# Expert weights as the stationary operand, scores of four heads in one run, attended values in 256 columns

## The edit

The weights w1 and w3 of all experts lie side by side, each padded from 341 to 384 columns. ScalarE reads the tile's expert number into a register and copies that expert's 768 columns, scaled by norm2, into one of two buffers. TensorE then takes these as the stationary operand in pieces of 128 columns, and the transposed tokens move, so that the hidden values come out transposed; the three back transpositions and their copies are gone, and `down` follows one tile behind `up` instead of two. The scaling of all experts' w1 and w3 ahead of stage two is gone.
In stage one the scores of four heads are one step ahead of `hidden_2` (there were two steps of two heads around it), the attended values are computed in eight matmuls of 256 columns instead of sixteen of 128, and the output projection in eight matmuls on 64 partitions each, into two banks. The first of `hidden_1`'s two matmuls waits for x2 as well.

```diff
 HID = 341
-HID_CHUNKS = [(0, 128), (128, 128), (256, HID - 256)]
+HID_CHUNKS = -(-HID // 128)
...
         wv = sb("wv", [128, KV_HEADS * HEAD_DIM])
-        wo = sb("wo", [128, DIM])
+        wo = sb("wo", [128, HEADS // KV_HEADS, DIM])
         wr = sb("wr", [128, EXPERTS])
-        w1e = sb("w1e", [128, EXPERTS, HID])
-        w3e = sb("w3e", [128, EXPERTS, HID])
-        w2e = sb("w2e", [128, EXPERTS, 3, DIM])
+        w13e = sb("w13e", [128, EXPERTS, 2 * HID_WIDE])
+        w13 = sb("w13", [128, 2, 2 * HID_WIDE])
+        w2e = sb("w2e", [128, EXPERTS, HID_CHUNKS, DIM])
         minus_half = sb("minus_half", [128, PER_GROUP])
         ln_eps = sb("ln_eps", [128, PER_GROUP])
         rms_eps = sb("rms_eps", [128, PER_GROUP])
...
         tokT = sb("tokT", [128, 2, 128])
         expert_space = probsT[:].rearrange("p h n -> p (h n)")
-        act_g, hh = (expert_space[:, 2 * n * HID:2 * (n + 1) * HID].rearrange("p (u n) -> p u n", u=2)
-                     for n in range(2))
-        hhT = sb("hhT", [128, 2, 3, 128])
+        act_g, hhT = (expert_space[:, 2 * n * HID_WIDE:2 * (n + 1) * HID_WIDE].rearrange("p (u n) -> p u n", u=2)
+                      for n in range(2))
         expert_out = sb("expert_out", [128, UNROLL, DIM])
         token = sb("token", [128, UNROLL], I32)
...
             act.wait_ge(experts_in, 16 * len(EXPERT_WEIGHTS))
-            act.activation(w1e[:], w1e[:], ACT.Copy, scale=norm2[:, 0:1])
-            act.activation(w3e[:], w3e[:], ACT.Copy, scale=norm2[:, 0:1]).then_inc(S("experts_scaled"), 1)
+            act.wait_ge(S("tables_done"), CHOICES)
+            def weights(n, u):
+                expert = act.value_load(tile_expert[0:1, bass.ds(n, 1)], min_val=0, max_val=EXPERTS - 1)
+                if since(n, 2):
+                    act.wait_ge(S("u_psum"), n - 1)
+                act.activation(w13[:, u % 2, :], w13e[:, bass.ds(expert, 1), :].rearrange("p e n -> p (e n)"),
+                               ACT.Copy, scale=norm2[:, 0:1]).then_inc(S("weights_done"), 1)
             def columns(n, u):
...
-                act.copy(tokT[:, u % 2, :], pa[0][:, 0:128]).then_inc(S("tokT_done"), 1)
-            def hidden_columns(n, u):
-                act.wait_ge(S("hhT_psum"), n + 1)
-                if since(n, 2):
-                    act.wait_ge(S("e_psum"), n - 1)
-                for c, (lo, m) in enumerate(HID_CHUNKS):
-                    if c != 1:
-                        parts = slice(0, 2) if c == 0 else slice(2, 3)
-                        last = act.copy(hhT[0:m, u % 2, parts, :],
-                                        pa[1][0:m, 128 * parts.start:128 * parts.stop].rearrange(
-                                            "p (c n) -> p c n", n=128))
-                last.then_inc(S("hhT_done"), 1)
+                act.copy(tokT[:, u % 2, :], pa[u % 2][:, 0:128]).then_inc(S("tokT_done"), 1)
             def expert(n, u):
+                if not (isinstance(n, int) and n == TILES - 1):
+                    weights(n + 1, u + 1)
                 act.wait_ge(S("g_psum"), n + 1)
                 if since(n, 2):
                     act.wait_ge(S("hh_done"), n - 1)
-                act.activation(act_g[:, u % 2, :], pb[u % 2][:, 0:HID], ACT.Silu).then_inc(S("g_done"), 1)
+                act.activation(act_g[:, u % 2, :], pb[u % 2][:, 0:HID_WIDE], ACT.Silu).then_inc(S("g_done"), 1)
                 if not (isinstance(n, int) and n == TILES - 1):
                     columns(n + 1, u + 1)
-                if since(n, 1):
-                    hidden_columns(n - 1, u + 1)
+            weights(0, 0)
             columns(0, 0)
             tiles(act, expert)
-            hidden_columns(TILES - 1, 1)
...
-                dve.tensor_tensor(x2[:].rearrange("p b c -> p (b c)"), pa[1][:], ln2[:].rearrange("p b c -> p (b c)"),
-                                  ALU.add).then_inc(S("x2_done"), 1)
+                for i in range(2):
+                    last = dve.tensor_tensor(x2[:, i::2, :], pa[(1, 0)[i]][:, 0:256].rearrange("p (m c) -> p m c", m=2),
+                                             ln2[:, i::2, :], ALU.add)
+                last.then_inc(S("x2_done"), 1)
...
                 for h in heads:
-                    dve.wait_ge(S("s_psum"), 2 * b + 1 + h // 2)
+                    dve.wait_ge(S("s_psum"), b + 1)
                     dve.wait_ge(S("probs_done"), 4 * b)
...
                 dve.wait_ge(S("u_psum"), n + 1)
                 if since(n, 2):
-                    dve.wait_ge(S("hhT_psum"), n - 1)
-                dve.tensor_tensor(hh[:, u % 2, :], pb[2 + u % 2][:, 0:HID], act_g[:, u % 2, :], ALU.mult
+                    dve.wait_ge(S("e_psum"), n - 1)
+                dve.tensor_tensor(hhT[:, u % 2, :], pb[2 + u % 2][:, 0:HID_WIDE], act_g[:, u % 2, :], ALU.mult
                                   ).then_inc(S("hh_done"), 1)
...
                     expert(n, u)
-                    if u >= 2:
-                        scale_out(n - 2, u - 2, i, choice)
-                    elif since(n, 2):
-                        scale_out(n - 2, u - 2 + UNROLL, i - 1, 0 if isinstance(i, int) and i <= TURNS else choice)
+                    if u >= 1:
+                        scale_out(n - 1, u - 1, i, choice)
+                    elif since(n, 1):
+                        scale_out(n - 1, UNROLL - 1, i - 1, 0 if isinstance(i, int) and i <= TURNS else choice)
             turn(0, 0)
...
             def project(c):
                 pe.wait_ge(S("yT_done"), c + 1)
-                for n in range(PER_GROUP):
-                    last = pe.matmul(pa[1][:, cols(n)], yT[:, cols(n)], wo[:], start=True, stop=True)
+                for m in range(PER_GROUP // 2):
+                    for j in range(HEADS // KV_HEADS):
+                        for i in range(2):
+                            n, part = 2 * m + i, slice(64 * i, 64 * i + 64)
+                            last = pe.matmul(pa[(1, 0)[i]][:, cols(m)], yT[part, cols(2 * m + j)], wo[part, j, :],
+                                             start=(j == 0), stop=(j == 1))
                 last.then_inc(S("wo_psum"), 1)
...
             def hidden_1(a, c):
                 if c is not None:
-                    pe.wait_ge(S("rsumT_done"), c + 1)
+                    pe.wait_ge(S("x2_done"), c + 1)
                 for n in range(2):
-                    if n and c is not None:
-                        pe.wait_ge(S("x2_done"), c + 1)
                     pe.matmul(pa[n][:], w1g[:, cols(n)], agg[:], start=True, stop=True).then_inc(S("hid_psum"), 1)
...
-            def scores(b, half):
+            def scores(b):
                 pe.wait_ge(S("qk_done"), 2 * b + 2)
-                heads = range(2 * half, 2 * half + 2)
-                for h in heads:
+                for h in range(HEADS):
                     pe.matmul(pb[1 + h][:], ident_bf[:], mask_rows[:], start=True, stop=False)
                 for n in range(PER_GROUP):
-                    for h in heads:
+                    for h in range(HEADS):
                         part = slice(32 * h, 32 * h + 32)
                         last = pe.matmul(pb[1 + h][:, cols(n)], qT[part, cols(n)], kT[part, cols(n)], start=False,
                                          stop=(n == 3))
                 last.then_inc(S("s_psum"), 1)
...
-                for n in range(PER_GROUP):
-                    for h in range(HEADS):
-                        last = pe.matmul(pb[0][32 * h:32 * h + 32, cols(n)], v[:, n, h % KV_HEADS, :],
-                                         probsT[:, h, cols(n)], start=True, stop=True)
+                for m in range(PER_GROUP // 2):
+                    for i in range(2):
+                        for g in range(KV_HEADS):
+                            n, part = 2 * m + i, 64 * i + 32 * g
+                            last = pe.matmul(pb[0][part:part + 32, 256 * m:256 * m + 256], v[:, n, g, :],
+                                             probsT[:, g::KV_HEADS, cols(n)], start=True, stop=True)
                 last.then_inc(S("y_psum"), 1)
...
-                           ("Ad", spread), ("Ac", hidden_1), ("B", scores_1), ("A", hidden_2), ("B", scores_2),
+                           ("Ad", spread), ("Ac", hidden_1), ("B", scores), ("A", hidden_2),
...
-            def up(n, u, e):
+            def up(n, u):
+                pe.wait_ge(S("weights_done"), n + 1)
                 pe.wait_ge(S("tokT_done"), n + 1)
                 if since(n, 2):
                     pe.wait_ge(S("g_done"), n - 1)
-                pe.matmul(pb[u % 2][:, 0:HID], tokT[:, u % 2, :], w1e[:, bass.ds(e, 1), :]
-                          .rearrange("p e n -> p (e n)"), start=True, stop=True).then_inc(S("g_psum"), 1)
+                for c in range(HID_CHUNKS):
+                    last = pe.matmul(pb[u % 2][:, cols(c)], w13[:, u % 2, cols(c)], tokT[:, u % 2, :], start=True, stop=True)
+                last.then_inc(S("g_psum"), 1)
                 if since(n, 2):
```

(88 more changed lines are left out.)

## The program it belongs to

```python
x = x + gnn(layernorm(x), adj)     # adj @ x, W1 (128x512), rmsnorm, silu, W2
z = layernorm(x)                   # causal attention: 4 heads, 2 KV heads of 32, rope
a = z + attention(rmsnorm(z)) @ wo.T
flat = rmsnorm(a)
tp, ti = top_k(softmax(flat @ router_w.T), 2)       # two of 8 experts per token
hh = silu(flat @ w1[e].T) * (flat @ w3[e].T)         # 128 -> 341 hidden
out += weights[:, e:e+1] * (hh @ w2[e].T)            # 341 -> 128
return x + a + out
```

## Baseline

| what | before |
|---|---|
| measured, median of 3 | 1622.2 us |
| profiled execution: its own time / its span | 1622.94 us / 1621.2 us |
| mean granted TensorE clock over the span | 0.976 |
| busy: TensorE, VectorE, GpSimd, ScalarE | 1421.0, 1059.2, 1010.7, 970.3 us |
| from 400 to 900 us (stage one), 500 us: busy TensorE, VectorE, ScalarE | 437.21, 447.35, 347.59 us |
| from 1020 to 1600 us (stage two), 580 us: busy TensorE, VectorE, ScalarE, GpSimd | 580.00, 236.61, 321.62, 397.48 us |
| stage two, ScalarE, mean of one: silu of 341 columns, copies of 256 and 128 columns | 456, 372, 265 ns |
| GpSimd's indirect add of a tile: one, and from start to start when it catches up (1311.85 to 1319.29 us) | 1553 ns, 1.86 us |

### Its profile

The page is one execution under the profiler, slowest core; times in us unless marked ns, Lnnn a source line. Parts: engine busy times, 40 slices in busy tenths (PEclk is TensorE's granted clock), DMA queues, the critical chain, the costliest instruction groups (busy, mean ns, idle before and its releaser), DMA issues. The chain is left out here.

```text
span 1621.2 us, 41521 instructions
## 1 busy us (share of the span) xinstructions
PE 1421.0 (88%) x10136; PEld 1062.1 (66%) x10169; DVE 1059.2 (65%) x3523; ACT 970.3 (60%) x3138; POOL 1010.7 (62%) x1002
## 2 busy tenths in 40 slices
PE   2888888888888888888888726999999999999997
PEld 1556566666656566666666524888888888888885
DVE  2688989898988989898988722444444444444443
ACT  0567676767676676767676614555555555555553
POOL 0346666666666666766666545666666666666765
PEclk9999999999999999999999957999999999999999
DMA  7011111111111111111110015444444444444443
GB/s 233 27 37 51 46 45 52 46 39 57 41 56 43 47 44 52 46 42 57 39 56 30 30 56 75 60 59 59 58 59 59 58 59 59 59 59 58 61 59 38
DMA packets 128433, 89.67 MB, mean 55 GB/s; under 512 B 20880, under 2 KB 115088, under 8 KB 128016
## 3 DMA queue, kind: packets, MB, share of 16 engines
q0 software_dynamic: 47872, 35.70, 16.1%
q1 hardware_dynamic: 79376, 53.32, 11.9%
q10 hardware_dynamic: 1152, 0.27, 0.2%
HBM read 41.46 MB, written 47.78 MB: 55 GB/s over the span
## 5 line engine op out<-in xcount | busy, mean ns | idle before, releaser
L456 POOL DMA_INDIRECT out<-expert_out,token x272 | 422.4, 1553 | 203.9 <-issue 134.1
L434 POOL DMA_INDIRECT sorted<-rows,slot x256 | 247.8, 968 | 190.9 <-DVE rows L846 120.4
L927 DVE TENSOR_TENSOR probsT<-pb,probsT 128x341 f32<-128x341 f32 x272 | 139.5, 513 | 230.0 <-ACT probsT L608 182.1
L608 ACT ACTIVATE probsT<-pb 128x341 f32<-128x341 f32 x272 | 124.0, 456 | 196.1 <-PE pb L1175 196.1
L1175 PE MATMUL pb<-w1e,tokT 128*128 x544 | 204.7, 457 | 1.0 <-ACT tokT L590 1.0
L1179 PE MATMUL pb<-w3e,tokT 128*128 x544 | 201.5, 452 | 0.0
L511 ACT ACTIVATE probs<-pb,neg_max 128x128 f32<-128x128 f32 x512 | 182.3, 407 | 0.4
L599 ACT COPY hhT<-pa 128x256 f32<-128x256 f32 (+1 forms) x544 | 145.1, 319 | 20.5 <-PE pa L1203 1.3
L1033 PE MATMUL pa<-w2g,hid 128*128 128x128 f32 x1024 | 122.8, 279 | 22.4 <-ACT hid L492 22.3
L1179 PEld LDWEIGHTS pb<-w3e,tokT 128*128 128x128 f32 x544 | 103.5, 190 | 53.6 <-issue 0.9
L1033 PEld LDWEIGHTS pa<-w2g,hid 128*128 128x128 f32 x1024 | 116.7, 192 | 29.1 <-ACT hid L492 29.1
(11 more groups left out here) (192 smaller groups left out, 3133.9 us busy)
## 6 DMA issues: line engine op xcount, KB each, us to landing
tile_in<-sorted SPq DMA_DIRECT2D x272, 66.0 KB, 2.0
xs<-in_x SPq DMA_DIRECT2D x32, 256.0 KB, 2.6
adj_in<-in_adj SPq DMA_DIRECT2D x32, 256.0 KB, 2.9
out<-xs SPq DMA_DIRECT2D x32, 256.0 KB, 2.3
out<-expert_out,token POOLq DMA_INDIRECT x272, 3.3
sorted<-rows,slot POOLq DMA_INDIRECT x256, 2.3
out<-zero_rows SPq DMA_DIRECT2D x1, 2048.0 KB, 21.0
w2e<-in_w2e SPq DMA_DIRECT2D x1, 1536.0 KB, 15.4
```

What stands on the lines that cost most here:

```text
L434: pool.indirect_dma_start(t["sorted"][:], bass.IndirectOffsetOnAxis(ap=slot[:, n, k:k + 1], axis=0), rows[:, n, :], None).then_inc(scatter ...
L456: pool.indirect_dma_start(t["out"][:], bass.IndirectOffsetOnAxis(ap=token[:, u:u + 1], axis=0), expert_out[:, u, :], None, compute_op=ALU. ...
L608: act.activation(act_g[:, u % 2, :], pb[u % 2][:, 0:HID], ACT.Silu).then_inc(S("g_done"), 1)
L927: dve.tensor_tensor(hh[:, u % 2, :], pb[2 + u % 2][:, 0:HID], act_g[:, u % 2, :], ALU.mult).then_inc(S("hh_done"), 1)
```

## On the chip

Change in run time: +1.1%.

The changed kernel takes 1638.23 us (median of four runs, 1637.61 to 1643.59) against 1621.82 us before: a ratio of 1.0111, 95% interval 1.0098 to 1.0124. It is slower by 1.1%.

What follows compares the result with a forecast made beforehand. The prediction took stage two to be bound by TensorE and expected a loss in stage one: 1622 us, minus 27 us in stage two, plus 13 us in stage one, gives 1608 us, range 1575 to 1640 us.

Steps and rivals of the forecast that it cites:

- Stage two, 27 us gained: Stage two: without back transpositions a tile takes 2.15 us, 0.10 us less, about 27 us over 272 tiles.
- The way to a slower kernel that the prediction named: Stage two: ScalarE's register load ahead of its copy stretches tiles to 2.35 us; total about 1662 us; slower had chance 0.26.
- Stage one, 13 us lost by a slip of 0.4 us a turn: Stage one: waiting for x2 and later scores delay the last silu and `gnn_out` 0.4 us a turn, 13 us over 32.
- half of the delay given back: Stage one: a shorter second half of the scores gives back about half of the 0.9 us delay in VectorE's maxima.
- 0.85 us that the prediction had estimated from shorter rows: Stage two: ScalarE's 768-column weight copy, about 0.85 us of 1.6 us busy a tile, estimated from 0.456 us for 341 columns.

## Looking back

### Why the prediction was wrong

The prediction was 1608 us, faster; the kernel takes 1638 us, slower by 1.1%. The main cause: `hidden_1`'s first matmul, which used to run while x2 was computed, now waits for x2 as well, because the projection writes into its bank. TensorE then stands idle for 2.18 us at a stretch in each turn of stage one, its granted clock falls to the lower level behind it in about two turns of three, and the work behind x2 is longer by that matmul too. With the projection's second half in another bank, so that this matmul need not wait, the changed kernel took 1585.2 us, a ratio to before of 0.9792 instead of 1.0111: the wait costs 3.2%, about 52 us. The kernel before with this wait alone took 1.8% more (1650.4 us against 1620.3 us).

- **Stage two, 27 us gained: the pace came out, the gain a little larger.** The step was that a tile goes from 2.25 to 2.15 us, since three transpositions (0.32 us) leave and twelve matmul instructions at 0.112 us take the place of 1.15 us. With stage two alone changed the kernel took 1586.8 us against 1618.5 us, 31.7 us less (0.9792 as a ratio, 34 us), and a tile 2.14 us in the mean. The way to a slower kernel that the prediction named, ScalarE's register load stretching the tile, did not come: ahead of each copy of 0.94 us stand 0.46 us of issue, and TensorE had no gap. That 1638 us still lies in the stated range of 1575 to 1640 us is luck, as it came about in stage one.
- **Stage one, 13 us lost by a slip of 0.4 us a turn: this step failed.** The sign and the place were right (the wait for x2, the later scores, the later `gnn_out`), but the loss is about 52 us. The step was worked out at the clock that the rows of before showed, 1.00, without a term for what the longer idle time does to it, and with half of the delay given back. At full clock a turn slips by 0.7 us, from 27.73 to 28.44 us. In the turns with the lower clock it slips by 2.4 us, to 30.1 us. From the end of x2 to the start of `gnn_out` it is 6.8 us before the change, 7.6 us after it at full clock, and 9.3 us at the lower one (615.93 to 625.21 us).
- **The shares of the loss, shown by runs.** With one throwaway matmul in the idle time the changed kernel took 1605.4 us, a ratio of 0.9918 instead of 1.0111: 1.9%, about 31 us, are the clock. From there to 0.9792, with the first matmul freed from the wait, it is 1.3%: about 20 us are the later start. The time is then that of stage two's change alone (0.9792), so the scores in one run, the attended values in 256 columns and the projection on 64 partitions together gain or lose nothing beyond the intervals, some 3 us; one by one they were not measured. So the 18 us (1.1%) by which the kernel is slower are what is left of 52 us lost in stage one when 34 us are gained in stage two.
- **The place of the scores** counts only while the wait is there: with the scores in two steps again and the wait kept, the kernel took 1619.9 us (1.0015), with turns of 28.07 and 29.7 us. So about 16 us of the 52 us need both the wait and the scores in one run ahead of `hidden_2`.

The trace of the changed kernel shows the clock at 1.00 through the idle stretch, 0.67 and 0.53 in the two stretches behind it, and 1.00 again 4.5 us after the first matmul. The Trainium skill, "TensorE: Matmul & The Clock Gate", section "HAM oscillation — how this bites in real kernels", describes a loop whose waits bring the clock down in every pass; here it was about two passes of three. What picks the turns stays open: slow and quick ones have the same idle time of 2.18 us ahead of them, but they follow each other in a regular order, two slow and one quick in all but one place. Nor did a longer stretch hit more turns: in the kernel before with this wait alone it was 2.47 us, and 12 of 27 turns were slow.

### What to carry to other kernels

When a matmul that used to run inside a wait is moved behind it, count three things: the wait itself, the matmul's length on the path, and what a longer idle stretch does to the clock of the next few microseconds. A bank shared by two steps can be such a move; look for one that is free at that time before accepting the wait. Where the wait can't go, a throwaway matmul inside it can be worth more than it costs (here 1605.4 us with it, 1638.2 us without).

### What the runs showed of the hardware

- An idle stretch of 1.31 to 1.63 us ahead of `hidden_1`'s matmuls in each turn left the clock at full speed through stage one's loop; one of 2.18 us lowered it in about two turns of three, and ones of 2.27 us (scores in two steps) and 2.47 us (the kernel before with the wait alone) in about half. At the ends of the loop shorter ones had the lower clock behind them too: 1.59 us in the changed kernel (0.55 from 940.86 to 944.10 us) and 1.52 us in the kernel before with the wait alone (0.57 from 114.81 to 118.00 us). There TensorE had waited 0.69 and 0.76 us for VectorE shortly before, so the length of one stretch does not settle it.
- Scores of four heads, each on its own 32 partitions, interleaved in one run: 32 instructions in 1.11 us (620.45 to 621.56), where 16 of two heads took 1.09 us before (619.62 to 620.71). The time saved on TensorE became idle time: with the wait for x2 gone again, TensorE stood idle for 1.77 us ahead of `gnn_out` instead of 0.69 us, with a turn as long as before. The projection on 64 partitions took 1.10 us with its 16 instructions (611.71 to 612.81 us), the one on 128 partitions 0.95 us with eight (613.71 to 614.66 us).
- ScalarE's copy of 128x768 float32 values with a scale took 0.936 us in the mean, against 0.85 us that the prediction had estimated from shorter rows.
